# One-hot rows of the count matrix stored as pairs of columns and compared with a doubled digit table

## Chip, cores and metric

The kernel runs on one core of one Trainium2 chip. The metric is the device time of that core for one execution, in microseconds (us). Engines are named as in the profile: PE (TensorE; PEld are its weight loads), DVE (VectorE), ACT (ScalarE), POOL (GpSimd), SP (SyncE).

## What is computed

A graph of 6250 nodes with 64 features and 206250 edges sorted by destination goes through four graph layers one after the other: a four-layer attention network (L0), an edge-softmax layer (L1), two graph convolutions with unweighted sums (L2), and a weighted sum (L3). After each of the four, the input is added and a layer norm is taken. What matters here is L1, L2 and L3:

```python
# L1: softmax weights a of the edges into each node
out = segment_sum(a[:, None] * x[src], dst, n)
# L2, twice: the same unweighted sum of neighbours
agg = segment_sum(h[src], dst, n);  out = h @ W_root.T + agg @ W_rel.T + b
# L3: weighted sum
out = segment_sum(x[src] * edge_weight[:, None], dst, n)
```

Because L2 needs the same unweighted sum twice, the kernel builds a matrix of counts (how many edges run from node s to destination slot d) once, keeps it in DRAM as bytes, and multiplies with it twice. The construction of that count matrix is what the change touches.

## The kernel before

The edges are cut into 1612 tiles of 128. `turn()` handles 52 tiles: 13 groups `h` of 4 tiles. There are 31 turns in a pass, and two passes: the first computes L1's sum, the second L3's. In a group, POOL gathers the 4 tiles' source rows by four indirect DMAs (line 588), DVE writes four 128x128 windows with the edge weights on their one-hot positions (line 1298), PE multiplies rows and windows (line 907), DVE adds the four products into the accumulator `acc` at a position read from a register (line 1318), and ACT copies the indices, positions and weights of the same group of the next turn into small staging tiles (lines 664 to 666). POOL waits for the staging of four groups at a time (at `h` = 0, 4, 8; line 585), the staging of a group waits for that group's sums on PE (line 679), and the buffers of gathered rows (`rowbuf`) are one turn deep: the gather of group `h` for the next turn cannot begin before the sums of group `h` in this turn.

In the first pass only, the count matrix is built between the groups. It has 74 blocks of 128 slots by 6272 nodes, handled as 37 double blocks of 16 units; a unit is 8 columns (`UC`) of the code table, one edge chunk of 64 edges per half of the partitions. For each unit

- DVE compares the low digits `loT` and high digits `hiT` of 8 columns with `iota_bf` and writes two one-hot tiles in a ring of four: `ohlo`, 8 rows of 128 (line 1310), and `ohhi`, 8 rows of 49 (line 1312), all bf16;
- PE makes 16 small products `ohlo[c]` x `ohhi[c]` (line 915), weights 64x128, moving 64x49, into PSUM;
- ACT converts the 784 columns of the counts to bytes in `adj` (line 676); SP stores a finished double block to DRAM (line 490).

The first six turns (`HEAVY`) carry two double blocks each, that is 32 units in a turn; the 25 turns after them (`LIGHT`, two turns in one loop body, and the last turn) carry one, that is 16 units. The second pass runs `turn()` with no units. DVE's order in a group `h` is: windows of `h + 1`, registers of the sums, the pairs of one-hots of `h`, the sums of `h`. PE's order is: sums of `h`, units of `h`. ACT's order is: byte copies of the units of `h`, then the staging of `h` for the next turn.

The one-hot compare before the change is

```python
nc.vector.tensor_tensor(ohlo[:, k % OHR, :, :], loT[:, col].unsqueeze(2).to_broadcast([P, UC, P]),
                        iota_bf[:, :].unsqueeze(1).to_broadcast([P, UC, P]), ALU.is_equal)
```

In it the code of a column stands still for the whole innermost run of 128 (or 49) digits, and the result has the 128 digits of one column next to each other.

Of the kernel before, what the change touches and what calls it, by code (L numbers as in the profile page):

```python
# [21 lines left out]
BF16 = mybir.dt.bfloat16  # L22
# [8 lines left out]
P = 128  # L31
# [71 lines left out]
def gnn(nc, x_in, src, dst, etype, eweight, conv_W, conv_b, att_W, conv_nw, conv_nb, hid_W, hid_b, hid_nw, hid_nb,  # L103
        head_w, head_b, tail_w, tail_b, rel_w, W1_root, W1_rel, b1, W2_root, W2_rel, b2, out):
    with ExitStack() as ctx:
# [156 lines left out]
        hi_row = share(1472, NRB * KC // 2, BF16)  # L262
        loT = share(3840, NDB * P // 2, BF16)
        hiT = flats[:, :, :].rearrange("p a t -> p (a t)")[:, 0:NDB * P // 2].bitcast(BF16)
        ohlo = share(0, OHR * UC * P // 2, BF16).rearrange("p (r s a) -> p r s a", r=OHR, a=P)
        ohhi = share(2048, OHR * UC * NB // 2, BF16).rearrange("p (r s a) -> p r s a", r=OHR, a=NB)
        adj = xT8.rearrange("p (h w a r) -> p h w a r", h=2, w=2, r=P)
        pieces = share(0, 3 * NB * F // 2, BF16).rearrange("p (k x) -> p k x", k=3)
        left = flats[:, :, :].rearrange("p a t -> p (a t)")[:, 0:NB * F]
# [466 lines left out]
        def _(pe):  # L736
# [163 lines left out]
            def turn(n, i, mi, ci, doubles):  # L900

                M = F + 1 if n == 0 else F
                for h in range(NQ):
                    pe.wait_ge(landed[h], i * (16 * GR * mi) + 16 * GR * (n * GIT + ci + 1))
                    pe.wait_ge(win_ready, i * (mi * NQ) + ((n * GIT + ci) * NQ + h + 1))
                    for j in range(GR):
                        nc.tensor.matmul(psum[0:M, sum_bank(h), j * WIN:(j + 1) * WIN], rowbuf[:, h * GR + j, 0:M],  # L907
                                         onewin[:, (h % WR) * GR + j, :], start=True, stop=True).then_inc(sum_psum, 1)
                    for d, k in units_after(h, len(doubles)):
                        md, cd, half = doubles[d]  # L910
                        pe.wait_ge(hot_ready, i * (md * UNITS) + (cd * UNITS + k + 1))
                        pe.wait_ge(adj_made, i * (md * UNITS) + (cd * UNITS + k + 1))
                        for w in range(2):
                            for c in range(UC):
                                mm = nc.tensor.matmul(psum[:, 2 * (k % 2) + w, c * NB:(c + 1) * NB], ohlo[KC * w:KC * w + KC, k % OHR, c, :],  # L915
                                                      ohhi[KC * w:KC * w + KC, k % OHR, c, :], start=True, stop=True)
                        mm.then_inc(adj_psum, 1)

            def block_step(n, q, r, before, load=True):
# [63 lines left out]
        def _(dve):  # L983
# [307 lines left out]
            def turn(n, i, mi, ci, doubles):  # L1291

                M = F + 1 if n == 0 else F
                for h in range(-1, NQ):
                    if h + 1 < NQ:
                        dve.wait_ge(edge_ready, i * (2 * NQ * mi) + 2 * ((n * GIT + ci) * NQ + h + 2))  # L1296
                        for j in range(GR):
                            ins = nc.vector.tensor_scalar(onewin[:, ((h + 1) % WR) * GR + j, :], iota_row[:, :], edges[:, 0, h + 1, j:j + 1],  # L1298
                                                          edges[:, 1, h + 1, j:j + 1], ALU.is_equal, ALU.mult)
                        ins.then_inc(win_ready, 1)  # L1300
                    if h < 0:
                        continue
                    tile = i * (mi * RING) + (ci * RING + h * GR)
                    bases = nc.values_load_multi_w_load_instructions(g_base[0:1, bass.ds(tile, GR)], engines=[mybir.EngineType.DVE],  # L1304
                                                                     min_val=0, max_val=N - 1)[1]
                    for d, k in units_after(h, len(doubles)):
                        md, cd, half = doubles[d]
                        dve.wait_ge(adj_psum, i * (md * UNITS) + (cd * UNITS + k + 1))
                        col = bass.ds(i * (md * P) + (cd * P + k * UC), UC)
                        nc.vector.tensor_tensor(ohlo[:, k % OHR, :, :], loT[:, col].unsqueeze(2).to_broadcast([P, UC, P]),  # L1310
                                                iota_bf[:, :].unsqueeze(1).to_broadcast([P, UC, P]), ALU.is_equal)
                        nc.vector.tensor_tensor(ohhi[:, k % OHR, :, :], hiT[:, col].unsqueeze(2).to_broadcast([P, UC, NB]),  # L1312
                                                iota_bf[:, 0:NB].unsqueeze(1).to_broadcast([P, UC, NB]), ALU.is_equal).then_inc(hot_ready, 1)
                    dve.wait_ge(sum_psum, tile + (n * TT + GR))
                    for j in range(GR):
                        done = tile + (n * TT + j + 1)
                        win = acc[0:M, bass.ds(bases[j], WIN)]
                        nc.vector.tensor_tensor(win, psum[0:M, sum_bank(h), j * WIN:(j + 1) * WIN], win, ALU.add).then_inc(added, 1)  # L1318
                        dve.wait_ge(added, done)  # L1319
# [2 lines left out]
            dve.wait_ge(g_loaded, 48)  # L1322
            dve.wait_ge(w_copied, 8)
            dve.wait_ge(code_read, CODES)
            with dve.Fori(0, HEAVY) as i:
                turn(0, i, 1, 0, [(2, 0, 0), (2, 1, 1)])
            with dve.Fori(0, LIGHT) as i:
# [116 lines left out]
```

## Time and profile before

| | us |
|---|---|
| median of 3 runs | 9677.45 |
| lowest and highest of the runs | 9661.45, 9680.72 |
| the profiled execution, its own time | 9671.22 |
| its span from the first to the last instruction | 9669.4 |

The mean granted TensorE clock of the profiled execution is 0.618. The rows further down come from that execution. Instructions are grouped by source line; "busy" is the sum of the durations in a group, "mean" is that of one instruction, and the idle time behind the bar is that of the engine just before instructions of this group, with what ended it. Matmuls are pipelined, so their durations overlap; their pace is read from how long a group of them takes in the timeline. "Remote" is a releaser that the profile couldn't name. One turn holds 52 gathers of line 588, so the number of these in a stretch gives the number of turns in it.

### The profile page before, as it was taken

How to read it: one execution, taken by the hardware profiler on the slowest of the kernel's cores; microseconds unless marked ns; L12 is line 12 of the kernel's file. 1: busy time of each engine (PE TensorE's matmuls, PEld its weight loads, DVE VectorE, ACT ScalarE, POOL GpSimd, SP SyncE). 2: the span in 40 equal slices, each digit the busy share in tenths (PEclk: the TensorE clock that was granted, in tenths of full speed). 3: DMA queues.
4: the chain of work that ended last, by engine and by line, in shares of the span. 5: the costliest groups of instructions: out<-in, count | busy, mean ns of one | idle time of the engine just before them, and what ended most of it. 6: DMA issues, size and time to landing. Idle time of an engine off the chain costs nothing. (4 is left out here: it accounts for less than half of the span.)

```text
span 9669.4 us, 177202 instructions
## 1 busy us (share of the span) xinstructions
PE 3857.7 (40%) x64404; PEld 3295.1 (34%) x64404; DVE 4791.0 (50%) x9543; ACT 1439.2 (15%) x3656; POOL 3810.2 (39%) x3797
## 2 busy tenths in 40 slices
PE   0043535252434443333333333999622222223222
PEld 0043535252323332222222233889522222222222
DVE  4556547383457765555555556434233333333334
ACT  4000010101012221111111111646200000000000
POOL 0112121303325555555555553000155555555554
PEclk9986868585765555555555555989655555555555
DMA  6321203030221111111111111534211111111111
GB/s 207 100 68 49 90 28 109 8 113 15 84 63 48 44 43 31 31 37 30 35 33 31 37 30 33 167 116 168 73 20 21 21 20 21 20 21 20 20 20 21
DMA packets 266130, 519.12 MB, mean 54 GB/s; under 512 B 120301, under 2 KB 132255, under 8 KB 265681
## 3 DMA queue, kind: packets, MB, share of 16 engines
q1 hardware_dynamic: 144525, 403.62, 12.8%
q0 software_dynamic: 121216, 111.75, 6.1%
q14 instruction: 320, 2.62, 0.1%
q8 instruction: 69, 1.13, 0.1%
HBM read 413.23 MB, written 105.99 MB: 54 GB/s over the span
## 5 line engine op out<-in xcount | busy, mean ns | idle before, releaser
L588 POOL DMA_INDIRECT arena<-x_d,stage x3224 | 3245.5, 1007 | 3763.2 <-ACT stage L664 2549.9
L907 PE MATMUL psum<-arena 128*65 128x128 f32 (+1 forms) x6448 | 1597.7, 422 | 2233.1 <-DVE arena L1298 1512.6
L1318 DVE TENSOR_TENSOR arena<-psum,arena 65x128 f32 (+1 forms) x3224 | 918.3, 285 | 2409.2 <-remote 918.2
L907 PEld LDWEIGHTS psum<-arena 128*65 128x65 f32 (+1 forms) x6448 | 1248.3, 221 | 2446.3 <-DVE arena L1298 1602.8
L915 PE MATMUL psum<-U 64*128 64x49 bf16 x9472 | 420.6, 215 | 1688.9 <-DVE U L1312 1293.2
L1298 DVE TENSOR_SCALAR arena<-iota_row,edges 128x128 f32<-128x128 f32 x3224 | 914.9, 358 | 339.5 <-issue 245.6
L815 PE MATMUL psum<-table,U 128*128 128x49 bf16 x24300 | 720.7, 186 | 651.4 <-issue 384.1
L915 PEld LDWEIGHTS psum<-U 64*128 64x128 bf16 x9472 | 335.1, 114 | 1885.1 <-DVE U L1312 1455.7
L815 PEld LDWEIGHTS psum<-table,U 128*128 128x128 fp8e4 x24300 | 676.7, 96 | 695.2 <-issue 685.1
L1310 DVE TENSOR_TENSOR U<-U,iota_bf 128x1024 bf16<-128x1024 bf16 x592 | 723.9, 1223 | 369.5 <-issue 365.1
L676 ACT CAST xT<-psum 128x784 uint8<-128x784 f32 x592 | 478.8, 812 | 2577.4 <-remote 1343.2
L928 PE MATMUL psum<-U,arena 128*128 128x64 bf16 x21756 | 665.0, 193 | 27.6 <-DVE arena L1361 23.9
L1166 DVE TENSOR_TENSOR U<-psum,arena 128x1470 f32<-128x1470 f32 x270 | 453.3, 1679 | 447.2 <-remote 360.6
L928 PEld LDWEIGHTS psum<-U,arena 128*128 128x128 bf16 x21756 | 647.2, 98 | 53.2 <-issue 53.2
L566 POOL DMA_INDIRECT gath<-scans_d,ends x196 | 206.7, 1054 | 977.0 <-DMA scans_d<-flats 918.5
L664 ACT COPY stage<-cont 128x4 int32 (+1 forms) x806 | 157.4, 195 | 2476.5 <-remote 1281.3
L558 POOL DMA_INDIRECT heads_d<-spread,starts x245 | 234.8, 958 | 643.6 <-DVE spread L1154 570.4
L1171 DVE TENSOR_REDUCE flats<-U 128x1470 f32 x270 | 454.6, 1684 | 61.1 <-DVE U L1166 60.9
L707 ACT CAST arena<-arena 128x3200 bf16<-128x3200 uint8 x148 | 422.9, 2858 | 282.3 <-PE psum L928 276.8
L1361 DVE CAST arena<-arena 128x3072 bf16<-128x3072 uint8 x148 | 260.5, 1760 | 384.2 <-PE psum L928 384.1
L795 PE MATMUL psum<-ident,X 128*64 128x128 f32 x539 | 96.7, 336 | 591.6 <-DVE X L1135 391.1
L1312 DVE TENSOR_TENSOR U<-flats,iota_bf 128x392 bf16<-128x392 bf16 x592 | 330.6, 558 | 0.6 <-issue 0.5
(245 smaller groups left out, 2401.7 us busy)
## 6 DMA issues: line engine op xcount, KB each, us to landing
U<-onehots SPq DMA_DIRECT2D x270, 480.0 KB, 3.3
arena<-adj_d SPq DMA_DIRECT2D x148, 784.0 KB, 4.3
adj_d<-xT SPq DMA_DIRECT2D x37, 1568.0 KB
arena<-x_d,stage POOLq DMA_INDIRECT x3224
U<-low_rows SPq DMA_DIRECT2D x54, 480.0 KB, 4.6
onehots<-U SPq DMA_DIRECT2D x54, 480.0 KB, 2.7
x_d<-X SPq DMA_DIRECT2D x3, 1568.0 KB, 9.1
flats<-heads_d SPq DMA_DIRECT2D x5, 810.0 KB, 4.9
```

The source lines that it names most:

```text
L588: nc.gpsimd.indirect_dma_start(out=rowbuf[:, h * GR + j, 0:F], out_offset=None, in_=x_d[u], in_offset=bass.IndirectOffsetOnAxis(ap=stage[: ...
L676: nc.scalar.copy(adj[:, half, :, :, k * UC:(k + 1) * UC], psum[:, 2 * (k % 2):2 * (k % 2) + 2, 0:UC * NB].rearrange("p w (s a) -> p w a s" ...
L707: nc.scalar.copy(adjb[:, r % 2, 0:HALF], adj8[:, r % 2, 0:HALF]).then_inc(cast_act, 1)
L815: mm = nc.tensor.matmul(pb[h * NBK + b][:, t * NB:(t + 1) * NB], ohb[:, h, c:c + P].bitcast(FP8), table[:, r, :], start=(r == 0), stop=(r ...
L907: nc.tensor.matmul(psum[0:M, sum_bank(h), j * WIN:(j + 1) * WIN], rowbuf[:, h * GR + j, 0:M], onewin[:, (h % WR) * GR + j, :], start=True, ...
L915: mm = nc.tensor.matmul(psum[:, 2 * (k % 2) + w, c * NB:(c + 1) * NB], ohlo[KC * w:KC * w + KC, k % OHR, c, :], ohhi[KC * w:KC * w + KC, k ...
L928: mm = nc.tensor.matmul(pb[r % 2][:, 0:F], adjb[:, r % 2, a * P:(a + 1) * P], pieces[:, k, a * F:(a + 1) * F], start=(a == 0 and k == 0), ...
L1166: nc.vector.tensor_tensor(picked[:, h, :, :].rearrange("p (b t) a -> p b t a", t=PB), banks, oha[:, bass.ds(t, CH), :].rearrange("p (b t) ...
L1171: nc.vector.tensor_reduce(peF[:, bass.ds(t, CH)], picked[:, h, :, :], AX, ALU.add).then_inc(pick_sum, 1)
L1298: ins = nc.vector.tensor_scalar(onewin[:, ((h + 1) % WR) * GR + j, :], iota_row[:, :], edges[:, 0, h + 1, j:j + 1], edges[:, 1, h + 1, j:j ...
L1310: nc.vector.tensor_tensor(ohlo[:, k % OHR, :, :], loT[:, col].unsqueeze(2).to_broadcast([P, UC, P]), iota_bf[:, :].unsqueeze(1).to_broadca ...
L1318: nc.vector.tensor_tensor(win, psum[0:M, sum_bank(h), j * WIN:(j + 1) * WIN], win, ALU.add).then_inc(added, 1)
```

## The change

Both one-hot tiles are stored as pairs of columns: index (pair, digit, column of the pair) in place of (column, digit). A new table `digits` holds each digit 0..127 twice, one beside the other, made once from `iota_bf` before the first turn; it lies in a free part of the shared tile `U`. Both compares now run over 4 pairs, 128 (or 49) digits, and the two columns of the pair as innermost run: the codes' innermost run is the two neighbouring codes, repeated for each digit, and the table's is a digit standing twice. PE takes column `c` as every second element of pair `c // 2`, for weights and for the moving operand. The number of instructions in a unit, their elements and the waits stay; the table adds one copy of 256 elements a partition.

```diff
-        ohlo = share(0, OHR * UC * P // 2, BF16).rearrange("p (r s a) -> p r s a", r=OHR, a=P)
-        ohhi = share(2048, OHR * UC * NB // 2, BF16).rearrange("p (r s a) -> p r s a", r=OHR, a=NB)
+        ohlo = share(0, OHR * UC * P // 2, BF16).rearrange("p (r s a e) -> p r s a e", r=OHR, a=P, e=2)
+        ohhi = share(2048, OHR * UC * NB // 2, BF16).rearrange("p (r s a e) -> p r s a e", r=OHR, a=NB, e=2)
+        digits = share(2832, P, BF16).rearrange("p (a e) -> p a e", e=2)
...
-  mm = nc.tensor.matmul(psum[...], ohlo[KC * w:KC * w + KC, k % OHR, c, :],
-                        ohhi[KC * w:KC * w + KC, k % OHR, c, :], start=True, stop=True)
+  mm = nc.tensor.matmul(psum[...], ohlo[KC * w:KC * w + KC, k % OHR, c // 2, :, c % 2],
+                        ohhi[KC * w:KC * w + KC, k % OHR, c // 2, :, c % 2], start=True, stop=True)
...
-  nc.vector.tensor_tensor(ohlo[:, k % OHR, :, :], loT[:, col].unsqueeze(2).to_broadcast([P, UC, P]),
-                          iota_bf[:, :].unsqueeze(1).to_broadcast([P, UC, P]), ALU.is_equal)
-  nc.vector.tensor_tensor(ohhi[:, k % OHR, :, :], hiT[:, col].unsqueeze(2).to_broadcast([P, UC, NB]),
-                          iota_bf[:, 0:NB].unsqueeze(1).to_broadcast([P, UC, NB]), ALU.is_equal).then_inc(hot_ready, 1)
+  for hot, code, wide in ((ohlo, loT, P), (ohhi, hiT, NB)):
+      ins = nc.vector.tensor_tensor(hot[:, k % OHR, :, :, :],
+                code[:, col].rearrange("p (s e) -> p s e", e=2).unsqueeze(2).to_broadcast([P, UC // 2, wide, 2]),
+                digits[:, 0:wide, :].unsqueeze(1).to_broadcast([P, UC // 2, wide, 2]), ALU.is_equal)
+  ins.then_inc(hot_ready, 1)
...
+  link(nc.vector.tensor_copy(digits, iota_bf[:, :].unsqueeze(2).to_broadcast([P, P, 2])))
   with dve.Fori(0, HEAVY) as i:
```

## Rows read from the trace of the kernel before

**Rows 1.** Windows: busy us of each engine in four turns with 32 units, 22 with 16, 28 with none.
```profile
core 0: us, PE busy (x) PEld busy (x) DVE busy (x) ACT busy (x) POOL busy (x), PEclk, DMA share, GB/s
2999.70:3449.50 449.80, 189.43 (x2465) 153.90 (x2464) 327.28 (x673) 116.53 (x284) 234.88 (x209) 0.50 0.15 44
3551.90:5762.50 2210.60, 828.50 (x7921) 642.30 (x7920) 1235.65 (x2993) 362.68 (x1210) 1205.16 (x1144) 0.50 0.13 33
7115.60:9513.10 2397.50, 693.62 (x2912) 562.51 (x2912) 819.47 (x2913) 145.97 (x1092) 1383.51 (x1457) 0.51 0.11 20
```
**Rows 2.** Groups by line, four turns with 32 units (2999.7 to 3449.5).
```profile
L588 POOL DMA_INDIRECT arena<-x_d,stage x209 | 236.0, 1129 | 230.0 <-ACT stage L664 170.2 <-issue 59.7
L1310 DVE TENSOR_TENSOR U<-U,iota_bf 128x1024 bf16<-128x1024 bf16 x128 | 156.3, 1221 | 53.1 <-issue 52.3 <-remote 0.8
...
L1318 DVE TENSOR_TENSOR arena<-psum,arena 65x128 f32 x208 | 59.6, 286 | 51.1 <-remote 29.1 <-DVE arena L1318 2.2
```
**Rows 3.** Groups by line, 22 turns with 16 units (3551.9 to 5762.5).
```profile
L588 POOL DMA_INDIRECT arena<-x_d,stage x1144 | 1205.2, 1053 | 1006.3 <-ACT stage L664 673.7 <-issue 332.7
...
L1318 DVE TENSOR_TENSOR arena<-psum,arena 65x128 f32 x1144 | 327.8, 287 | 641.4 <-remote 392.4 <-PE psum L907 120.3 <-issue 10.3
L676 ACT CAST xT<-psum 128x784 uint8<-128x784 f32 x352 | 285.8, 812 | 1847.9 <-remote 1016.2 <-PE psum L915 778.9 <-issue 52.8
```
**Rows 4.** Groups by line, 28 turns with no units (7115.6 to 9513.1).
```profile
L588 POOL DMA_INDIRECT arena<-x_d,stage x1457 | 1384.5, 950 | 1024.5 <-ACT stage L664 603.8 <-issue 420.7
...
L1318 DVE TENSOR_TENSOR arena<-psum,arena 64x128 f32 x1456 | 412.2, 283 | 1426.8 <-issue 748.8 <-remote 390.2 <-PE psum L907 162.2
```
**Rows 5.** Timeline, 16 units in a turn: from the end of a burst of gathers to the next.
```profile
4383.69 0.95 POOL L588 DMA_INDIRECT arena<-x_d,stage  x1 [0.30 <-issue]
...
4387.00 1.56 DVE L1318 TENSOR_TENSOR arena<-psum,arena 65x128 f32 x4 [8.94 <-remote]
...
4388.69 1.11 DVE L1298 TENSOR_SCALAR arena<-iota_row,edges 128x128 f32<-128x128 f32 x4
4390.59 1.23 DVE L1310 TENSOR_TENSOR U<-U,iota_bf 128x1024 bf16<-128x1024 bf16 x1 [0.79 <-issue]
4391.73 0.56 DVE L1312 TENSOR_TENSOR U<-flats,iota_bf 128x392 bf16<-128x392 bf16 x1
4392.20 1.54 DVE L1318 TENSOR_TENSOR arena<-psum,arena 65x128 f32 x4
4392.34 0.56 PEld L915 LDWEIGHTS psum<-U 64*128 64x128 bf16 x16 [8.95 <-DVE U L1312]
4392.35 0.69 PE L915 MATMUL psum<-U 64*128 64x49 bf16 x16 [8.56 <-DVE U L1312]
...
4392.97 1.97 PE L907 MATMUL psum<-arena 128*65 128x128 f32 x8
4393.07 0.81 ACT L676 CAST xT<-psum 128x784 uint8<-128x784 f32 x1 [4.92 <-PE psum L915]
4393.78 0.20 ACT L664 COPY stage<-cont 128x4 int32 x1
...
4394.76 1.05 POOL L588 DMA_INDIRECT arena<-x_d,stage  x1 [10.12 <-ACT stage L664]
```
**Rows 6.** Page, part 5, whole span: the two compares, and a one-source cast.
```profile
L1310 DVE TENSOR_TENSOR U<-U,iota_bf 128x1024 bf16<-128x1024 bf16 x592 | 723.9, 1223 | 369.5 <-issue 365.1
...
L1361 DVE CAST arena<-arena 128x3072 bf16<-128x3072 uint8 x148 | 260.5, 1760 | 384.2 <-PE psum L928 384.1
...
L1312 DVE TENSOR_TENSOR U<-flats,iota_bf 128x392 bf16<-128x392 bf16 x592 | 330.6, 558 | 0.6 <-issue 0.5
```
**Rows 7.** Line 1382: a two-source f32 subtraction, its durations.
```profile
L1382 DVE TENSOR_TENSOR flats<-flats,U x2: 3426/3426/3426, 6048.3 to 6486.4; 128x3136 f32<-128x3136 f32 x2
```
**Rows 8.** Timeline of POOL, 32 units: two gathers, between compares and beside them.
```profile
3266.88 0.94 POOL L588 DMA_INDIRECT arena<-x_d,stage  x1 [0.30 <-issue]
3268.13 1.92 POOL L588 DMA_INDIRECT arena<-x_d,stage  x1 [0.30 <-issue]
```

More of the change, by code:

```diff
@@ L914, in turn @@
                             for c in range(UC):
-                                mm = nc.tensor.matmul(psum[:, 2 * (k % 2) + w, c * NB:(c + 1) * NB], ohlo[KC * w:KC * w + KC, k % OHR, c, :],
-                                                      ohhi[KC * w:KC * w + KC, k % OHR, c, :], start=True, stop=True)
+                                mm = nc.tensor.matmul(psum[:, 2 * (k % 2) + w, c * NB:(c + 1) * NB], ohlo[KC * w:KC * w + KC, k % OHR, c // 2, :, c % 2],
+                                                      ohhi[KC * w:KC * w + KC, k % OHR, c // 2, :, c % 2], start=True, stop=True)
                         mm.then_inc(adj_psum, 1)
```

## Prediction

> **What bounds the kernel now.** I first cut the span by what the change touches: the compares run only in the first pass of turns, from about 2850 to 6010 us. A turn has 52 gathers, so the windows give turn lengths [rows 1]: 449.8 us for 4 turns with 32 units, 112.5 each; 2210.6 for 22 turns with 16 units, 100.5 each; 2397.5 for 28 turns of the second pass, which has no units, 85.6 each. So 16 units cost a turn 14.9 us and the next 16 another 12.0, 26.8 together. No engine is busy all the time: DVE 327.28 / 4 = 81.8 of 112.5 us and 1235.65 / 22 = 56.2 of 100.5 [rows 1].
>
> Then I asked which wait ends last. POOL stands still for ACT's staging copies: 170.2 / 4 = 42.6 us a turn with 32 units, 673.7 / 22 = 30.6 with 16, 603.8 / 28 = 21.6 with none [rows 2 to 4]. Its gathers are also longer: 1129, 1053 and 950 ns [rows 2 to 4], over 52 gathers 9.3 and 5.4 us more than in the second pass. Longer waits (21.0 and 9.0 us more) and longer gathers make 30.3 and 14.4, against 26.8 and 14.9 from the windows: the cost of the units reaches the end through POOL in these two ways.
>
> The timeline shows what such a wait holds [rows 5]. The last gather of a burst starts at 4383.69; DVE has waited 8.94 us for late products and adds them at 4387.00; then windows, one pair of compares (1.23 and 0.56 us), PE's 16 products (0.69), ACT's byte copy (0.81), the staging copy at 4393.78, and the next gather at 4394.76. The compares stand in the chain, once per wait with 16 units, between a fixed start (the late products) and POOL. With 32 units DVE waits for products only 29.1 / 4 = 7.3 us a turn, against 512.7 / 22 = 23.3 with 16 [rows 2, 3]: there DVE's own work is nearly the whole chain.
>
> The granted clock is 0.50 in all three stretches [rows 1], which is 1.2 GHz; I leave it there, since PE's work stays.
>
> **The change, part by part.** *The compares.* They take 1223 ns for 1024 elements and 558 for 392 [rows 6]: 665 / 632 = 1.052 ns an element, and 146 ns fixed. The f32 subtraction has the same price (3136 elements in 3426 ns, 1.046 each with the same fixed part) [rows 7]. No two-source operation of this trace goes faster. The nearest one that does has one source: line 1361, 3072 elements in 1760 ns, 0.525 each after the same fixed part [rows 6]. So the bounds of the new price are 1.052 and 0.525 ns an element. I take 0.525, since now the codes, the table and the result all have two bf16 neighbours innermost, where before the code stood still: 1024 x 0.525 + 146 = 684 ns, 392 x 0.525 + 146 = 352. From start to start a pair now takes 4392.20 - 4390.59 = 1.61 us [rows 5]; 0.745 less is 0.87, 46% off. Over 592 units DVE has 441 us less to do, 23.8 us in a turn with 32 units and 11.9 with 16.
>
> Why 0.525 and not 1.052: the Trainium skill says in "VectorE: DVE Perf Modes", "What auto-detection actually checks", that two 16-bit results a cycle need step one on every tensor, and in "Vector Engine (DVE) Microarchitecture Reference", "5.1 Performance modes", that one element read over and over as a source kept a two-source operation at one per cycle, while a short row read over and over ran at two. The trace agrees with the first half (1.052 ns); nothing in it shows the second. By these pages the saving stands as above; by the trace's two-source rows alone it is nothing.
>
> *PE reading every second element.* No row shows PE with a step of two. Below, the bound is no change: 16 products in 0.69 us, 43 ns each, their loads (0.56 us) inside that time [rows 5]. Above, the pace of 4-byte elements, line 907: 8 products in 1.97 us, 246 ns each [rows 5], 3.9 us a unit. A gain is excluded, because neither the columns nor their number shrink. I take no change: the loads have slack behind the products, and it is the same operation. The cover is that a unit's products have until the next pair to finish.
>
> *The table.* One copy of 256 elements on DVE before the first turn, with its own wait: by the compares' prices 0.28 to 0.42 us; 0.4 on the path, once. Queued behind it are the first turn's windows. No other wait is added, and nothing changes queue; the DMAs and ACT's copies stay.
>
> *What reaches the end.* Two ways. First: everything that a turn with units has above the second pass shrinks by the compares' 46%: 14.9 x 0.46 = 6.8 and 26.8 x 0.46 = 12.3 us; 25 x 6.8 + 6 x 12.3 = 244. Second, by POOL's two losses: the longer gathers are those beside compares (1.92 us against 0.94 [rows 8]), and shrink with their durations (1.78 to 1.04, 42%): 2.3 and 3.9 us; the waits lose one pair each, three a turn, 3 x 0.745 = 2.2 with 16 units, and with 32, where DVE is the chain, 46% of 21.0, 9.7. That is 4.5 and 13.6: 25 x 4.5 + 6 x 13.6 = 194. I take the middle, 219. The profiled execution has 9671.2 (span 9669.4), 6 below the median, so I make the sum against it: 9671.2 - 219 + 0.4 = 9453. What is late next: ACT's staging still waits for PE's products and its own byte copies, and the gathers cannot go under 52 x (0.94 + 0.30) = 64.5 us a turn.
>
> **Rivals.** *A, DVE is the chain everywhere.* All 441 us reach the end: 9230. For it: 7.3 us of waiting with 32 units. Against it: with 16, DVE waits 23.3 us a turn, and a faster DVE arrives earlier at the same late product.
>
> *B, the late products take the place of what is saved.* While a burst of gathers runs, PE's products come late (ACT's byte copies idle 1016.2 us for a releaser without a name, DVE 392.4 [rows 3]), and the second pass has such waits without units (DVE 390.2 [rows 4]). If the lateness goes by the burst and not by DVE, only the pairs behind it count, 2.2 and 9.7 us, and the gathers gain nothing: 25 x 2.2 + 6 x 9.7 = 113, 9558; if turns with 32 units also run into it, as little as 55, 9616.
>
> *C, the compares keep 1.05 ns an element.* The arrangement does not do what it says; 0.4 us for the table: 9672. Against it only the pages above.
>
> *D, slower: PE pays for the step.* At 246 ns a product, PE needs 32 x 3.9 + 13 x 1.97 = 150 us in a turn with 32 units, 38 over today's 112.5, so 6 x 38 = 228; with 16 units PE fits (88 of 100), but each of three waits has a unit in its chain, 3.2 longer less 0.745: 3 x 2.5 = 7.5, x 25 = 188. Together 416: 10087. It decides from where a unit loses on PE what its pair wins on DVE, 0.69 + 0.745 = 1.43 us for 16 products, 90 ns each. Against it: 43 ns today with the loads hidden.
>
> **How the numbers follow.** The forecast (9453, by itself 9400 to 9510) has a chance of 0.66, A 0.09, B 0.13, C 0.06, D 0.06. The range goes from 9290, most of the way to A, to 9650, above B; it leaves out C, D and most of A, 0.19. About 0.2%, 19 us, is what a measurement can tell from no change. Faster by more: forecast, A and nearly all of B, 0.86; the same: C and the rest of B, 0.08; slower: 0.06.
>
> **What would show it.** The compares' means: 684 and 352 ns (C: 1223 and 558). The 16 products of a unit: 0.69 us in the timeline (D: above 1.43). Turn lengths from the count of gathers: 100 or so with 32 units, 95 with 16, 85.6 in the second pass; the gathers' means nearer to 950. For B: DVE's wait for products longer by nearly as much as the compares are shorter, most of all with 16 units. For A: turns of 89 us. The prediction is wrong if the turns don't shorten though the compares do, or if the second pass changes, which holds no compare.

## The result, and the profile after

The changed kernel takes 9842.37 us against 9668.10 before: 1.0178 times as long [1.0167, 1.0189], 174 us slower. The forecast was 9453 with a range up to 9650, so both are wrong. The profiled execution after has a span of 9837.0 us. First come the windows of the same turns as in [rows 1]: four with 32 units, 22 with 16, 28 of the second pass.

```profile
core 0: us, PE busy (x) PEld busy (x) DVE busy (x) ACT busy (x) POOL busy (x), PEclk, DMA share, GB/s
2999.40:3467.70 468.30, 201.20 (x2465) 156.97 (x2464) 231.78 (x673) 115.90 (x284) 208.74 (x209) 0.50 0.15 42
3582.50:5927.90 2345.40, 835.08 (x7921) 641.58 (x7920) 965.46 (x2993) 363.11 (x1210) 1115.10 (x1144) 0.50 0.12 31
7280.00:9680.60 2400.60, 695.63 (x2912) 563.95 (x2912) 819.46 (x2913) 146.03 (x1092) 1384.41 (x1456) 0.51 0.11 20
```

A turn takes 117.1, 106.6 and 85.7 us, where it took 112.5, 100.5 and 85.6. DVE has 327.28 - 231.78 = 95.5 us less to do in the first stretch and 270.2 in the second, as forecast (23.9 and 12.3 a turn), yet the turns with units are 4.6 and 6.1 us longer. 6 x 4.6 + 25 x 6.1 = 180 us covers the whole loss (174 us by the medians). The granted clock and the second pass are unchanged.

The groups by line show who waits longer: first the 22 turns with 16 units (compare [rows 3]), then the four with 32 ([rows 2]). Columns: busy us and mean ns of one, then idle us ahead of it with its releasers.

```profile
L589 POOL DMA_INDIRECT arena<-x_d,stage x1144 | 1115.1, 975 | 1232.7 <-ACT stage L665 900.2 <-issue 332.5
L1320 DVE TENSOR_TENSOR arena<-psum,arena 65x128 f32 x1144 | 327.7, 286 | 981.7 <-remote 809.9 <-issue 32.2 <-PE psum L908 23.5
L677 ACT CAST xT<-psum 128x784 uint8<-128x784 f32 x352 | 285.9, 812 | 1982.3 <-remote 1248.5 <-PE psum L916 711.0 <-issue 22.8
L1312 DVE TENSOR_TENSOR U<-U 128x1024 bf16<-128x1024 bf16 x352 | 243.4, 691 | 325.2 <-issue 322.8 <-remote 2.4
L1312 DVE TENSOR_TENSOR U<-flats,U 128x392 bf16<-128x392 bf16 x352 | 124.8, 355 | 6.2 <-issue 5.4
...
L589 POOL DMA_INDIRECT arena<-x_d,stage x209 | 209.8, 1004 | 282.2 <-ACT stage L665 221.5 <-issue 60.7
L1320 DVE TENSOR_TENSOR arena<-psum,arena 65x128 f32 x208 | 59.6, 286 | 149.4 <-remote 127.8 <-DVE arena L1320 1.1 <-issue 0.3
```

The compares are as fast as forecast. DVE's wait for sums went from 392.4 to 809.9 us, 17.8 to 36.8 a turn, and ACT's wait for products from 1016.2 to 1248.5, all "remote": by the profile the work had ended, and the releaser has no name. The parts that name PE fell (120.3 to 23.5 and 778.9 to 711.0); both parts together, DVE's wait for sums grew from 23.3 to 37.9 us a turn. POOL's wait for staging went from 30.6 to 40.9 us a turn, and its gathers from 1053 to 975 ns, 4.1 us a turn less. 10.3 - 4.1 = 6.2: the 6.1 us of the windows. With 32 units DVE now waits for sums 127.8 / 4 = 32 us a turn, where it waited 7.3.

The timeline shows what a late product is. It is one burst of 16 gathers in a turn with 16 units; the gathers go on until 4486.80.

```profile
4466.45 1.05 POOL L589 DMA_INDIRECT arena<-x_d,stage  x1 [10.08 <-ACT stage L665]
4467.47 0.69 DVE L1312 TENSOR_TENSOR U<-U 128x1024 bf16<-128x1024 bf16 x1 [0.78 <-issue]
4467.81 1.17 POOL L589 DMA_INDIRECT arena<-x_d,stage  x1 [0.30 <-issue]
4468.35 0.69 DVE L1312 TENSOR_TENSOR U<-U 128x1024 bf16<-128x1024 bf16 x1
4468.49 0.69 PE L916 MATMUL psum<-U 64*128 64x49 bf16 x16 [1.86 <-DVE U L1312]
4469.36 0.69 PE L916 MATMUL psum<-U 64*128 64x49 bf16 x16 [0.18 <-DVE U L1312]
4469.98 1.97 PE L908 MATMUL psum<-arena 128*65 128x128 f32 x8
...
4473.81 0.69 PE L916 MATMUL psum<-U 64*128 64x49 bf16 x16 [1.86 <-DVE U L1312]
4474.62 0.95 POOL L589 DMA_INDIRECT arena<-x_d,stage  x1 [0.31 <-issue]
...
4475.85 0.18 PEld L908 LDWEIGHTS psum<-arena 128*65 128x65 f32 x1 [0.25 <-issue]
4476.59 0.81 ACT L677 CAST xT<-psum 128x784 uint8<-128x784 f32 x1 [5.80 <-remote]
...
4481.69 1.55 DVE L1320 TENSOR_TENSOR arena<-psum,arena 65x128 f32 x4 [7.93 <-remote]
...
4486.97 0.51 PE L916 MATMUL psum<-U 64*128 64x49 bf16 x11 [9.62 <-issue]
4487.92 0.20 PE L916 MATMUL psum<-U 64*128 64x49 bf16 x1 [0.44 <-issue]
4489.33 0.33 PE L916 MATMUL psum<-U 64*128 64x49 bf16 x4 [1.22 <-issue]
4489.50 0.81 ACT L677 CAST xT<-psum 128x784 uint8<-128x784 f32 x1 [11.82 <-remote]
```

The products that start at 4469.36 end at 4470.05, but ACT reads them at 4476.59; those of 4473.81 end at 4474.51, and ACT reads them at 4489.50. The profile models the ends of products; but PE ran eight more products at their usual pace behind the first of these (4469.98, 1.97 us), so it had not stopped for them. The trace records each semaphore increment: PE's come at 4476.56 and 4489.48, 6.5 and 15 us after the work, the last only when the gathers are over. PE's own instructions come apart too (the 16 products after 4486.97 take 2.7 us instead of 0.69). Two pairs of short compares put two units into the first 4 us of the burst, and the sums behind them queue. The kernel before also puts two units into little more than the first 5 us of a burst, and there ACT reads both at once:

```profile
4363.21 1.04 POOL L588 DMA_INDIRECT arena<-x_d,stage  x1 [15.93 <-ACT stage L664]
4364.56 1.71 POOL L588 DMA_INDIRECT arena<-x_d,stage  x1 [0.30 <-issue]
4366.57 1.31 POOL L588 DMA_INDIRECT arena<-x_d,stage  x1 [0.30 <-issue]
4366.72 0.81 ACT L676 CAST xT<-psum 128x784 uint8<-128x784 f32 x1 [4.10 <-PE psum L915]
4368.33 0.81 ACT L676 CAST xT<-psum 128x784 uint8<-128x784 f32 x1 [0.80 <-PE psum L915]
```

These two units end at 4366.68 and 4368.29, and their increments come within 0.02 us. The second and third gather of the burst take 1.71 and 1.31 us here, 1.17 and 0.95 after the change.

### The profile page after: what moved, and what is told of

It is laid out like the page before. It is cut to its first block and busy times, and to the rows that moved or that the text cites. A ratio compares the mean times of both kernels' runs of the same rounds, so it can differ in the third digit from the quotient of the medians.

```text
span 9837.0 us, 177203 instructions
## 1 busy us (share of the span) xinstructions
PE 3889.0 (40%) x64404; PEld 3302.7 (34%) x64404; DVE 4342.4 (44%) x9544; ACT 1439.1 (15%) x3656; POOL 3675.2 (37%) x3797
## 5 line engine op out<-in xcount | busy, mean ns | idle before, releaser
L589 POOL DMA_INDIRECT arena<-x_d,stage x3224 | 3110.9, 965 | 4073.2 <-ACT stage L665 2858.4
L1312 DVE TENSOR_TENSOR U<-U 128x1024 bf16<-128x1024 bf16 x592 | 408.6, 690 | 460.6 <-issue 421.7
L796 PEld LDWEIGHTS psum<-ident,X 128*64 128x64 f32 x539 | 60.6, 133 | 626.5 <-DVE X L1136 390.9
```

Of the source, the lines that this page charges most:

```text
L589: nc.gpsimd.indirect_dma_start(out=rowbuf[:, h * GR + j, 0:F], out_offset=None, in_=x_d[u], in_offset=bass.IndirectOffsetOnAxis(ap=stage[: ...
L1312: ins = nc.vector.tensor_tensor(hot[:, k % OHR, :, :, :], code[:, col].rearrange("p (s e) -> p s e", e=2).unsqueeze(2).to_broadcast([P, UC ...
```

## Measures used for the runs

Late: us from the end of a unit's last product (as the profile models it) to its recorded increment. It is given as the mean over all units of a stretch of turns with 16 units (3600 to 5500 us; 5200 where the kernel is shorter), and over those that end in a burst, between gathers that start less than 3 us apart (a dash where pauses after every group leave no bursts). Spacing: mean start to start of gathers less than 3 us apart, same stretch. Turns: by the count of gathers, mean of the same 4, 22 and 28 turns as above. Ratio: to the kernel before, beside it on the same chip. The kernel before beside them has medians of 9522 and 9524 us in two sets of runs and of 9659 to 9670 in the others, so ratios are compared, not times. Beside 9522 and 9524 ran pairs_slow, half_rows, after_64rows, after_pause1 and the ahead1 kernels but after_ahead1_inc; the changed kernel ran beside 9668 alone, and why the sets differ is not known.

| kernel | ratio [95%] | turns 32 / 16 / none | spacing | late: all, in a burst |
|---|---|---|---|---|
| before | 1 | 112.5 / 100.5 / 85.6 | 1.37 | 3.3, 4.5 |
| changed | 1.0178 [1.0167, 1.0189] | 117.1 / 106.6 / 85.7 | 1.28 | 4.5, 7.9 |
| pairs_slow | 1.0057 [1.0031, 1.0083] | 111.6 / 99.2 / 84.1 | 1.36 | 2.9, 4.0 |
| half_rows | 1.0168 [1.0134, 1.0202] | 113.3 / 102.9 / 84.5 | 1.28 | 4.3, 7.1 |
| after_64rows | 1.0277 [1.0260, 1.0294] | 118.5 / 106.5 / 84.2 | 1.25 | 4.6, 8.2 |
| half_products | 0.9986 [0.9973, 0.9998] | 110.5 / 99.9 / 85.9 | 1.28 | 3.7, 5.5 |
| after_pause1 | 1.0027 [1.0016, 1.0038] | 102.8 / 100.7 / 84.7 | 1.91 | 0.1, 0.1 |
| after_pause | 1.1007 [1.0974, 1.1041] | 136.2 / 134.1 / 85.8 | 2.50 | 0.3, 0.3 |
| after_space2 | 1.0294 [1.0276, 1.0311] | 114.8 / 111.0 / 85.7 | 1.28 | 5.2, 8.9 |
| after_space6 | 0.9824 [0.9801, 0.9846] | 113.2 / 91.2 / 86.0 | 1.43 | 3.9, 5.4 |
| after_fill2 | 1.0235 [1.0218, 1.0252] | 129.1 / 106.5 / 85.2 | 1.30 | 3.8, 6.5 |
| after_fill1 | 1.0419 [1.0402, 1.0436] | 128.2 / 114.3 / 85.0 | 1.27 | 5.1, 9.1 |
| before_ahead1 | 0.9594 [0.9563, 0.9626] | 103.3 / 83.3 / 83.1 | 1.39 | 2.2, 2.5 |
| after_ahead1 | 0.9509 [0.9471, 0.9546] | 90.7 / 83.9 / 82.3 | 1.31 | 3.4, 4.4 |
| after_ahead1_inc | 0.9527 [0.9511, 0.9543] | 95.4 / 86.6 / 84.8 | 1.30 | 3.3, 4.2 |
| before_ahead1_group | 0.9257 [0.9242, 0.9273] | 91.0 / 84.7 / 76.7 | 1.63 | 0.6, - |
| after_ahead1_group | 0.9080 [0.9062, 0.9098] | 85.3 / 78.5 / 76.6 | 1.50 | 3.0, - |

## Is it the speed of the compares, or the layout?

Theory 1 says that the speed itself does the harm, theory 2 that the layout does (PE's reads with a step of two). pairs_slow keeps the pairs and undoes the speed:

```
-  hot[:, k % OHR, :, :, :]                    # innermost: the two columns of a pair
+  hot[:, k % OHR, :, :, :].rearrange("p s a e -> p s e a")    # innermost: the digits
```

> The pair layout, its table and TensorE's step-two reads stay as in the changed kernel; only the compares walk the digits innermost again, so that they should take about 1223 and 558 ns as before the change instead of 690 and 355. Theory 1, the speed of the compares itself lengthens the first-pass turns (VectorE gets into the next sums and units earlier, while the gathers of a burst still run, and TensorE's results then come late from 3 to 5 us into a burst instead of from 10 us): the time goes back to that of the kernel before, 9650 to 9690 us, light turns to 100.5 us. Theory 2, the layout costs it (step-two weight and moving reads of the 9472 products): the time stays at 9830 us or rises, light turns at 106 us or more.

half_rows leaves the old layout and shortens the compares another way:

```
-  ohlo[:, k % OHR, :, :], loT[:, col].unsqueeze(2).to_broadcast([P, UC, P])
+  ohlo[:, k % OHR, 0:UC // 2, :], loT[:, col].unsqueeze(2).to_broadcast([P, UC // 2, P])
```

> The kernel before, in the old layout and with one element at a time, but each compare fills only four of a unit's eight columns (the other four keep what was there, so the counts of half the columns are not computed). The compares should take 0.69 and 0.35 us as in the changed kernel, with nothing of the layout. Theory 1 (speed of the compares): as slow as the changed kernel, 9810 to 9870 us, light turns at 105 to 108 us. Theory 2 (layout): the saving that was forecast appears, 9400 to 9520 us, light turns at 93 to 96 us.

Groups by line in 22 turns with 16 units, first of pairs_slow, then of half_rows:

```profile
L589 POOL DMA_INDIRECT arena<-x_d,stage x1145 | 1204.8, 1052 | 989.0 <-ACT stage L665 656.3 <-issue 332.8
L1312 DVE TENSOR_TENSOR U<-U,iota_bf 128x1024 bf16<-128x1024 bf16 x352 | 456.2, 1296 | 258.7 <-issue 255.5 <-remote 3.1
L1320 DVE TENSOR_TENSOR arena<-psum,arena 65x128 f32 x1144 | 326.7, 286 | 599.9 <-remote 370.1 <-PE psum L908 109.6 <-issue 6.1
```
```profile
L588 POOL DMA_INDIRECT arena<-x_d,stage x1145 | 1115.7, 974 | 1165.4 <-ACT stage L664 832.9 <-issue 332.6
L1318 DVE TENSOR_TENSOR arena<-psum,arena 65x128 f32 x1144 | 327.7, 286 | 899.3 <-remote 674.3 <-PE psum L907 103.6 <-DVE arena L1318 7.3
L1310 DVE TENSOR_TENSOR U<-U,iota_bf 128x512 bf16<-128x512 bf16 x352 | 243.5, 692 | 330.6 <-issue 323.5 <-remote 7.1
```

With long compares DVE's remote wait (370.1) and the gathers (1052 ns) are those of before; with short ones in the old layout they are near those of the change (674.3, 974 ns), and so is the time (1.0168). These two ran in the same set, and half_rows is the slower by 100 us. It is the speed. What pairs_slow has over the kernel before, 0.57% or 54 us, is about what its compares cost more than the old ones: 1296 and 599 ns instead of 1223 and 558, 114 ns by 592 units, 67 us (1.0057 on 9668 is 9723, a little over the 9650 to 9690 expected). So the layout and PE's step of two cost nothing that shows.

## Do the late increments need the gathers?

Both kernels without the first pass's gathers:

```
+  if n == 0:
+      pool.sem_inc(given, 1)      # PE waits for this in the place of landed[h]
+      continue
```

> The kernel before without the indirect gathers of the first pass (1612 of 3224; GpSimd raises a semaphore for each group in their place, so the first pass sums whatever stands in the row buffers). It is the base for the next run: what a first-pass turn takes when nothing is gathered beside it. Theory 1 (TensorE's results come late only while gathers are issued): heavy turns well under 112 us, light turns under 80 us. Theory of the layout: no statement.

> The changed kernel with the same edit. Theory 1: without gathers beside them the shorter compares pay as forecast, at least the 194 us of the low way up to the 441 us of all units (592 times 0.74 us), so this run ends 190 to 440 us ahead of the kernel before with the same edit, and TensorE's increments follow its products within 0.1 us. Rival (the compares or the layout take something that has nothing to do with the gathers, TensorE's step-two reads among it): this run ends level with or behind the kernel before with the same edit.

They take 8954.2 us (0.9265 [0.9236, 0.9293]) and 8526.6 us (0.8823 [0.8796, 0.8850]): the change saves 428 us. Windows of 22 turns with 16 units, columns as above, first of before_nogather, then of after_nogather:

```profile
3497.20:5150.10 1652.90, 787.17 (x7920) 646.11 (x7920) 1213.75 (x2993) 365.92 (x1210) 0.00 (x0) 0.50 0.05 22
```
```profile
3343.70:4737.40 1393.70, 782.15 (x7920) 642.30 (x7920) 954.26 (x2993) 365.93 (x1210) 0.00 (x0) 0.51 0.06 26
```

75.1 and 63.4 us a turn, 11.8 less; with 32 units 102.0 and 78.4, 23.6 less. Increments are 0.01 us late in both. So without gathers the compares stand on the path in every turn and the 441 us nearly all reach the end, which was rival A. The loss needs the gathers.

## What of the gathers: their spacing, their number, their rows

A pause of GpSimd after each gather of the first pass, three memsets (after_pause) or one (after_pause1):

```
   nc.gpsimd.indirect_dma_start(...)
+  nc.gpsimd.memset(pause[:, :], 0.0).then_inc(paused, 1)
+  pool.wait_ge(paused, ...)
+  pool.sem_inc(pool_ok, 1)
```

> The changed kernel with a pause of some 0.5 us (three tiny memsets, each waited for) after every gather of the first pass, so that gathers start about 1.8 us apart instead of 1.27. Theory 1a (it is GpSimd's issuing of gathers back to back that holds TensorE's increments up): they come within 0.5 us although the bursts last longer (16 x 1.8 = 29 us), the waits between bursts fall from 10 to 19 us to 3 to 6 us, and a light turn is 52 x 1.8 + 3 x 5 = 109 us or less, so the time stays near 9840 us (9750 to 9900) although 24 us of pauses stand in each turn. Theory 1b (lateness follows the number of gathers, whatever their spacing): the waits stay at 10 to 19 us, a light turn is 94 + 40 = 134 us, and the time rises by some 850 us.

> The changed kernel with one pause instead of three after every gather of the first pass, so that gathers start some 1.87 us apart (0.95 us, a memset of 0.14 us and 0.78 us to the next gather) instead of 1.27 or, with three pauses, 2.47. Theory 1a: increments within 0.5 us of the products, hardly a wait between bursts, light turns at 97 to 104 us, below the 106 us without pauses although GpSimd idles 31 us more in each; the whole at 9600 to 9800 us by the time of the kernel before at 9668 us. Rival (1.87 us is still too dense): late increments stay, light turns at 115 us or more.

Groups by line of after_pause1, 22 turns with 16 units:

```profile
L591 POOL DMA_INDIRECT arena<-x_d,stage x1145 | 1099.9, 961 | 949.2 <-POOL pause L594 861.6 <-issue 87.6
L1326 DVE TENSOR_TENSOR arena<-psum,arena 65x128 f32 x1144 | 329.3, 288 | 919.3 <-PE psum L914 799.1 <-DVE arena L1326 8.0 <-issue 0.5
L683 ACT CAST xT<-psum 128x784 uint8<-128x784 f32 x352 | 279.4, 813 | 1856.5 <-PE psum L922 1856.5
```

The word "remote" is gone from these lines: the waits have their products as releaser, and increments are 0.1 us late. The waits for staging are gone as well; GpSimd is now busy or pausing all the time (52 x 1.91 = 99 of 100.7 us). Idling GpSimd this way brings the changed kernel from 1.0178 to 1.0027. In after_pause the three pauses made 1.2 us and not the 0.5 expected, so its turn is 52 x 2.50 = 130 of 134 us of gathers and pauses; that it hits the 134 us of theory 1b is chance, since the waits of that theory are not there.

after_64rows gathers half the rows (`out=rowbuf[0:64, ...]`, `ap=stage[0:64, ...]`), half_products computes half the products (`for c in range(0, UC, 2)`):

> The changed kernel with gathers of 64 rows instead of 128 in the first pass (the other 64 rows of a buffer keep what was there, so half of the first pass's edges are not summed); the number of gathers, waits and instructions is the same. Theory 1d (what holds the increments up is counted in rows, that is in descriptors and packets): increments within 0.5 us, light turns well below the 100.5 us of the kernel before, near the 63 to 70 us of the changed kernel without gathers if a gather becomes shorter too. Rival 1e (counted in gather instructions): the increments in a burst stay some 8 us late on average, light turns above 95 us.

> The changed kernel with only every second of the 16 products of a unit (8 instead of 16; the counts of the odd columns are not computed). The products themselves save about 8 x 43 = 344 ns a unit at the pace of the trace, at most 592 x 0.34 = 200 us. Theory 1c (while gathers are issued, TensorE's increments are held up by each of its instructions in turn): the lateness of the units' increments halves, light turns fall below the 100.5 us of the kernel before, the whole below 9668 us by this chip's measure, that is a ratio under 1.0. Rival (held up for a fixed time per increment or burst, whatever the number of products): the time stays within 0.5% of the changed kernel.

GpSimd's DMA queue from 3600 to 5500 us (packets, MB, share of the engines' time), first of the changed kernel, then of after_64rows:

```profile
q0 software_dynamic: 29551, 30.31, 8.3%
```
```profile
q0 software_dynamic: 29600, 15.21, 4.1%
```

With half the rows a gather still takes 938 ns and increments are as late as before that edit (8.2 us in a burst, 7.9 before it), as rival 1e had it: rows and bytes are not what holds them up. The packets did not change, 32 a gather in both kernels, so theory 1d is tested for rows and bytes alone; whether packets matter stays open. With half the products they are 5.5 us late, not half of 7.9, and the kernel is 0.9986 of before; its gain over the changed kernel, 0.0192 of 9662 or 186 us, is about what the products themselves take (592 x 8 x 43 ns = 204 us), so that run does not tell their number from their time: the ratio that theory 1c named came, the halved lateness did not.

## Why do short compares make it worse?

A gather beside a compare is slow. Of the 982 gathers in the stretch of before, the 341 that run beside compares for over 0.3 us in all take 1.25 us on average, the 396 with neither compares nor windows beside them 0.94. After the change it is 143 of 922, at 1.09 us. The Trainium skill says in "SBUF — State Buffer", "SBUF: two separate sides", that a VectorE operation with two SBUF inputs and a GpSimd operation that reads SBUF shut each other out; the trace agrees in direction (1.25 against 0.94 us): these means show 0.3 us more, less than a whole compare of 1.22. So theory 2a: the long compares slowed GpSimd and thereby kept gathers apart (1.37 us, now 1.28). First, small steps of spacing, two or six increments by GpSimd after each gather:

```
+  for _ in range(SPACE):          # 2, 6
+      pool.sem_inc(pool_ok, 1)
```

> The changed kernel with two semaphore increments of GpSimd after each gather of the first pass and nothing else; they should add some 0.05 to 0.2 us to the 1.28 us between gathers and bring them near the 1.365 us at which the gathers of the kernel before start on average, since its longer compares slow a gather that runs beside them (1.25 us against 0.94). Theory 2a (it is this slowing of the gathers by the long compares that kept the increments moving, and the short compares took it away): the lateness of the units in a burst falls from 7.9 us to the 4.5 us of the kernel before or below, and the time to 1.000 of the kernel before or less. Rival (the lateness comes with the order and pace of VectorE and TensorE themselves): lateness and time stay as in the changed kernel, 1.013 to 1.02.

> The same with six increments after each gather, some 0.15 to 0.6 us more between gathers. Theory 2a: the lateness falls further, to under 2 us in a burst, and the time to 0.97 to 1.00 of the kernel before as long as 52 gathers stay under 90 us a turn. Rival: as in after_space2, plus what GpSimd loses, 1.02 to 1.06.

Two increments left the spacing at 1.28, so they were no test of it, and cost 1.2% on top; no theory here had that. Six brought 1.43 and 0.9824: turns with 16 units take 91.2 us, 15 less, although the gathers alone need 8 us more. Lateness fell to 5.4 us in a burst, not under 2 as expected. The direction against the changed kernel holds. But the mean spacing alone does not set the lateness: at 1.43 us it is above the 4.5 us that the kernel before has at 1.37, and at 1.28 it goes from 5.5 (half_products) to 8.9 (after_space2).

Then two operations of the same length ahead of each pair of compares, an addition with two SBUF sources and a reduction with one:

```
+  nc.vector.tensor_tensor(fill, iota_row[...], ident[...], ALU.add).then_inc(filled, 1)      # after_fill2
+  nc.vector.tensor_reduce(fill[:, 0, 0:1], iota_row[...], AX.XY, ALU.add).then_inc(filled, 1) # after_fill1
```

> The changed kernel; ahead of each pair of compares VectorE also does an f32 addition of two SBUF tensors, 128x512, into a place that nobody reads: about 0.68 us, which gives a unit back what the short compares saved (0.745 us). Theory 2a (an operation of VectorE with two SBUF sources slows the gather beside it, as the long compares did, 1.25 us against 0.94, and this kept the increments moving): gathers start 1.34 to 1.38 us apart on average, the lateness in a burst falls from 7.9 us to about 4.5, the time is within 1% of the kernel before, 0.995 to 1.010. Rival (the pace of VectorE alone decides): the same time here, and in the next run too. If neither holds: 1.02 to 1.05, the time of the changed kernel and what the addition costs.

> The same with an operation of one SBUF source in the place of the addition: a reduction of 128x512 f32, about 0.68 us too. Theory 2a: it does not slow the gathers, they stay 1.28 to 1.30 us apart, the increments stay 7 us late or more, and the time stays at 1.015 of the kernel before or above, up to 1.06 since VectorE has 0.68 us a unit more to do. Rival (the pace of VectorE alone decides): within 1% of after_fill2, 0.995 to 1.010.

The gathers and the added operation, 3600 to 5500 us, first of after_fill2, then of after_fill1:

```profile
L590 POOL DMA_INDIRECT arena<-x_d,stage x920 | 909.0, 988 | 984.9 <-ACT stage L666 718.5 <-issue 266.4
L1312 DVE TENSOR_TENSOR U<-iota_row,ident 128x512 f32<-128x512 f32 x289 | 199.5, 690 | 283.5 <-issue 251.6 <-remote 31.9
```
```profile
L590 POOL DMA_INDIRECT arena<-x_d,stage x867 | 832.1, 960 | 1077.0 <-ACT stage L666 826.7 <-issue 250.3
L1312 DVE TENSOR_REDUCE U<-iota_row 128x1 f32<-128x512 f32 x269 | 184.0, 684 | 183.8 <-issue 177.6 <-remote 6.2
```

The addition slows gathers (those beside it or compares 1.14 us), the reduction does not (those beside it 0.95, those beside the compares there 0.99). At the same length the kernel with the addition is 178 us faster, 1.0235 against 1.0419, and its turns with 16 units are no longer than those of the changed kernel although DVE has 11 us more in each. So the pace of DVE alone falls as the cause. But 0.995 to 1.010, which theory 2a gave, was not reached: the spacing came back only to 1.30, not 1.37. The slowing of gathers is part of what the long compares gave; that it is all of it was not shown.

The traces also speak against a rival that no run was made for, that short compares harm only by placing units earlier in a burst. The second unit of a burst ends 4.8 us into it in after_fill2 and 4.7 in after_fill1, nearly the same place, yet its increment is 5.5 us late in the one and 15.3 in the other; the first four gathers of the burst start 1.42 and 1.29 us apart. In the kernel before and in pairs_slow it is 1.7 us late at 1.55 us, in the changed kernel 7.8 at 1.37 (means over bursts of at least 14 gathers, 3600 to 5500 us). after_space6 does not fall in line (9.3 us at 1.39), so the spacing is not the whole of it.

## A version that beats both

GpSimd waited for the indices of four groups before the first of them. With AHEAD = 1 in the place of 4 it waits for one:

> The kernel before with the same edit: GpSimd waits for one group of four gathers at a time. Theory 1: the bursts go here too; light turns of 100.5 us fall to 85 to 97 us, second-pass turns (85.6 us) fall too, the whole to 9100 to 9550 us, and it stands behind the changed kernel with the same edit by the 194 to 441 us that the compares save. Rival (the lateness follows the gathers whatever their spacing): within 1% of 9668 us. Theory 2 (layout): this run ends well ahead of the changed kernel with the same edit.

> The changed kernel, but GpSimd waits for the indices of one group of four gathers at a time instead of four groups, so that a turn's 52 gathers start earlier and no longer come in bursts of 16, 16 and 20 with waits of 10 to 20 us between them. Theory 1: the late products go with the long bursts; with the gathers spread out the turns fall to the chain's own work, light turns to 80 to 95 us, the whole to 9000 to 9500 us. Rival: gather time is the bound once a burst is gone, 52 gathers at 1.27 us are 66 us a turn and the rest of a turn stays; or the lateness follows the gathers whatever their spacing, then the time stays within 1% of 9842 us. Theory 2 (layout) says nothing of this run but a loss that stays beside the same run of the kernel before.

Both gain 4 to 5% on the kernel before. The waits for staging fall from 900.2 to 405.2 us in the 22 turns of the changed kernel; the late increments get less late but do not go (7.9 to 4.4 us in a burst), so theory 1 was right on the time and only in part on its reason. The change is 86 us ahead here, not the 194 to 441 expected: 12.6 us in a turn with 32 units, nothing with 16. Then a pause after each group of four gathers, in both passes:

> The changed kernel with waits for one group of indices at a time, as in after_ahead1, and in both passes one small pause of GpSimd after each group of four gathers (a 64-byte memset that is waited for; with its wait such a step took about 0.9 us after a gather in after_pause). Four gathers at 1.25 us and the pause are 5.9 us a group, 77 us a turn. Theory 1a (gathers issued back to back hold the other engines' increments up, a pause lets them through): the late increments go, turns come down to 77 to 80 us from the 84 and 82 us of after_ahead1, and the run ends 2 to 3% ahead of after_ahead1, at 0.915 to 0.935 of the kernel before. Rival (a group of four is already long enough to hold them up, or 0.9 us is too short): turns of 83 to 90 us, 0.95 of the kernel before or more.

> The kernel before with the same two edits of GpSimd. Without gathers its light turns took 75 us and its heavy turns 103 us, those of the changed kernel 63 and 79. Theory 1a: heavy turns at 103 us, light turns at 78 to 82 us, second-pass turns as in the changed kernel with the same edits; so it ends 140 us (six heavy turns at 23 us) to 200 us behind that kernel, and the change pays once the gathers leave room. Rival: level with it, or ahead.

> The changed kernel with waits for one group of indices at a time and six semaphore increments after each group of four gathers in place of the memset of after_ahead1_group. If six increments make a pause of 0.2 to 0.6 us, a turn of gathers is 52 x 1.25 + 13 x 0.4 = 70 us instead of 77. Theory 2a: turns of 72 to 77 us in both passes, 0.87 to 0.905 of the kernel before. Rival (so short a pause lets too few increments through): turns of 79 us or more, above 0.908.

Groups by line of after_ahead1_group, 22 turns with 16 units:

```profile
L591 POOL DMA_INDIRECT arena<-x_d,stage x1144 | 1129.5, 987 | 554.3 <-issue 480.6 <-POOL pause L593 63.1 <-ACT stage L670 10.6
```

Staging is waited for 10.6 us in 22 turns, against 900.2. after_ahead1_group takes 8646 us beside 9524 of the kernel before, 9.2% less, and the kernel before with the same edits 8815: here the change is worth 169 us, within the 140 to 200 expected. Increments are still 3 us late in it, where theory 1a had them gone, but they no longer set the turn: 52 gathers 1.50 us apart are 78 of its 78.5 us. Six increments per group instead of the memset and its wait gave nothing (0.9527, where theory 2a had 0.87 to 0.905): gathers stayed 1.30 us apart, so the pause that was worked out did not come.

## Why the prediction was wrong

*The price of a compare*: right. 684 and 352 ns were forecast; 691 and 355 came, a pair from start to start 0.88 us (4467.47 to 4468.35), 0.87 forecast. Rival C is out.

*PE's step of two*: right. 16 products take 0.69 us as before, and pairs_slow has PE at no loss. Rival D, the forecast's way of being slower, is out.

*The table*: one copy of 548 ns, where 280 to 420 was worked out; it changes nothing.

*What reaches the end*: the step that failed. Both ways let POOL's waits shrink with the compares, the first by 46% of what the units cost, the second by one pair for each wait behind the late products, which it took as a fixed start (2.2 us a turn). The start was not fixed: the products came later, and the waits got 10.3 us longer with 16 units and 12.8 with 32. The second way also counted the gathers' shortening as a gain. It came, larger than worked out (4.1 us a turn where 2.3 stood), and with it came the denser gathers (1.28 us apart where 1.37 stood) between which PE's increments are held up longer. The rows for this were there: "remote" waits of 8.94 us behind work that had ended [rows 5], and gathers of 1.92 us beside compares against 0.94 [rows 8]. I read the two as separate; the runs with pauses show that the first depends on how close the gathers come.

*Rival B* named the late products and had a smaller gain than the forecast, but let them take no more than was saved: 9616. Its condition, that lateness goes by the burst and not by DVE, is refuted by half_rows, where shorter compares alone go with 7.1 us of lateness in a burst instead of 4.5. Its sign, DVE waiting longer by nearly as much as the compares are shorter, was passed: 14.6 us a turn against 12.3. That lateness can grow when an engine gets faster stood in none of the cases, so the range ended at 9650.

*Rival A* had the right price (23.8 and 11.9 us a turn, measured 23.6 and 11.8) for a kernel without gathers beside the compares.

*Where the text said it would be wrong*: turns that don't shorten though the compares do. That is what came; the second pass stayed at 85.7 us. One reading was a little off: the granted clock of the third stretch in [rows 1] is 0.51, not 0.50; nothing rests on it.

## What to carry to other kernels

A wait that ends "remote" long after its producer stopped is a resource of its own: find what runs during it (here GpSimd's gathers back to back) before counting on work ahead of it, and let it grow in one of the cases. Before making an engine faster, look at whom its slow instructions slowed; that slowing may have been pacing something. Where one engine issues in bursts, try to spread the bursts first (smaller groups to wait for, a short pause after each): on the kernel before that was worth 709 us (9524 to 8815), four times what the change had cost, and with it the faster compare paid too.

## What was not expected of the hardware

While GpSimd issued indirect gathers 1.25 to 1.3 us apart, PE's semaphore increments came up to 20 us after the work (19.8 the most in the changed kernel from 3600 to 5500 us), and PE's instructions came out one by one. At 1.9 us apart it was 0.1 us. The lateness does not depend on the gather's rows (64 or 128), and a gather of 64 rows takes nearly as long as one of 128 (938 and 975 ns). By which way the gathers hold up PE's increments was not found; every execution timed here was also recorded, so no run shows whether the recording takes part. Two extra semaphore increments per gather, hidden beside it, cost 1.2% of the kernel; that is unexplained. A one-element-at-a-time compare that writes every second bf16 takes 1296 ns where one that writes neighbours takes 1223; its access pattern also has one dimension more, and which of the two costs this was not tested.
